# Self-attention: the sine part of the rotated queries added onto the cosine part by accumulating transfers

**Profiler page.** How to read it: one execution, slowest core, us unless ns; L and a number is a source line. 1 busy time by engine, 2 the same in 40 slices (tenths; PEclk the granted TensorE clock), 3 DMA queues, 4 the chain that set the end, 5 groups by cost and what they waited for, 6 DMA issues and landing times. The chain is left out here.

```text
span 1728.9 us, 38830 instructions
## 1 busy us (share of the span) xinstructions
PE 1538.6 (89%) x12491; PEld 884.8 (51%) x12491; DVE 1178.8 (68%) x2497; ACT 891.9 (52%) x1765; POOL 851.8 (49%) x960
## 2 busy tenths in 40 slices
PE   6999999999999999985888988888897897699998
PEld 3575757576666667561222323222233564466655
DVE  6758585766747574736778778788886885466643
ACT  4444445353535354443667767777775431355531
POOL 3342424251424334147576677677762677243464
PEclk9999999999999999996888889888998998899999
DMA  6000000000000000002333332332320122443278
GB/s 225 1 2 1 1 0 0 0 0 0 0 0 0 0 0 0 1 27 69 94 92 85 92 94 86 89 106 73 91 59 13 49 85 89 116 119 115 83 139 172
DMA packets 57640, 97.93 MB, mean 57 GB/s; under 512 B 7904, under 2 KB 42720, under 8 KB 57536
## 3 DMA queue, kind: packets, MB, share of 16 engines
q1 hardware_dynamic: 41216, 69.10, 13.6%
q0 software_dynamic: 15312, 27.44, 6.3%
q10 hardware_dynamic: 1024, 0.26, 0.1%
HBM read 69.09 MB, written 27.56 MB: 56 GB/s over the span
## 5 line engine op out<-in xcount | busy, mean ns | idle before, releaser
L970 DVE TENSOR_REDUCE b_mx<-b_bank 128x2 f32<-128x512 f32 x512 | 338.1, 689 | 100.2 <-PE b_bank L1034 96.6
L940 ACT ACTIVATE b_pr<-b_bank 128x512 f32<-128x512 f32 x512 | 294.0, 596 | 138.6 <-PE b_bank L1049 131.7
L1034 PE MATMUL b_bank<-b_kst,b_yst 32*128 32x256 f16 x1024 | 192.1, 300 | 82.6 <-POOL b_yst L843 28.6
L238 POOL TENSOR_TENSOR a_at<-a_a,a_at 128x512 f16<-128x512 f32 x128 | 147.5, 1163 | 220.6 <-ACT a_at L329 220.6
L415 DVE TENSOR_TENSOR a_qcs<-a_bank,a_tabq 128x512 f32<-128x512 f32 x256 | 162.1, 682 | 63.9 <-PE a_bank L107 63.3
L1049 PE MATMUL b_bank<-b_yst,b_kst 32*128 32x256 f16 x1024 | 191.9, 298 | 0.0
L1063 PE MATMUL b_bank<-b_pr,b_vst 128*32 128x256 f32 x2048 | 185.7, 439 | 1.2 <-ACT b_num L926 0.5
L1034 PEld LDWEIGHTS b_bank<-b_kst,b_yst 32*128 32x128 f16 x1024 | 55.7, 95 | 254.9 <-DVE b_mx L970 81.9
L107 PE MATMUL a_bank<-a_wh,a_at 128*128 128x256 f16 x512 | 139.6, 273 | 0.0
L105 PE MATMUL a_bank<-a_wh,a_at 128*128 128x256 f16 x512 | 139.6, 273 | 0.0
L106 PE MATMUL a_bank<-a_wl,a_at 128*128 128x256 f16 x512 | 139.6, 273 | 0.0
(11 more groups left out here) (213 smaller groups left out, 3923.7 us busy)
## 6 DMA issues: line engine op xcount, KB each, us to landing
b_c<-in_ctxS SPq DMA_DIRECT2D x32, 512.0 KB, 6.7
b_y<-y_rows SPq DMA_DIRECT2D x128, 96.0 KB
c_z<-z_slots SPq DMA_DIRECT2D x71, 132.0 KB
x_res<-y_parts POOLq DMA_DIRECT2D x16, 512.0 KB, 6.3
b_wst<-in_wC SPq DMA_DIRECT2D x14, 512.0 KB, 7.1
a_at<-in_wA SPq DMA_DIRECT2D x10, 512.0 KB, 6.4
x_res<-in_x SPq DMA_DIRECT2D x8, 512.0 KB, 8.6
y_rows<-b_y SPq DMA_DIRECT2D x32, 128.0 KB
```

Of the source, the lines that this page charges most:

```text
L238: nc.gpsimd.tensor_tensor(head_cols(aTl, kv, p), a32[:, p % 2], head_cols(aTh, kv, p), ALU.subtract).then_inc(a_lo, 1)
L940: nc.scalar.activation(pr[:, 4 * (t % 2) + ORDER[k], :], B[3 + TURN[t % 2][k]][:, :], ACT.Exp, scale=1.0 / (S_Y * S_C * float(np.sqrt(XD)) ...
L970: nc.vector.tensor_reduce(out=mx[:, t % 4, k::XJ].unsqueeze(2), in_=B[k % 2][:, :].rearrange("p (t l) -> p t l", t=2), axis=AX.X, op=ALU.m ...
L1034: ins = nc.tensor.matmul(B[k % 2][:, q * Q:(q + 1) * Q], yst[rows, r, h, q * P:(q + 1) * P], kst[rows, r, h * Q:(h + 1) * Q], start=True, ...
```

**Starting point.**

| | before |
|---|---|
| time, median of 3 runs | 1741.42 us (1740.45 to 1743.28) |
| profiled execution: its own time | 1730.71 us |
| profiled execution: its span | 1728.9 us |
| TensorE (PE) busy | 1538.6 us, 89% of the span |
| VectorE (DVE) busy | 1178.8 us, 68% |
| ScalarE (ACT) busy | 891.9 us, 52% |
| GpSimd (POOL) busy | 851.8 us, 49% |

**Computes.**

```python
q = (x @ Wq).reshape(B, L, H, HD)
k = (x @ Wk).reshape(B, L, HKV, HD)
...
q = q * cos + jnp.roll(q, shift=1, axis=-1) * sin
k = k * cos + jnp.roll(k, shift=1, axis=-1) * sin
...
attn = jnp.einsum('bhqd,bhkd->bhqk', q, k) / math.sqrt(HD)
attn = jax.nn.softmax(attn, axis=-1)
out = jnp.einsum('bhqk,bhkd->bhqd', attn, v)
```

**Modification.** The two query products are added before the scores. VectorE writes them as before; then `roll_q` lets GpSimd issue two accumulating transfers for each key/value head and group: 127 partitions of 8 KB of the sine part are added onto the cosine part one partition further down, and the last partition is added onto the first. `scores` has one product per tile and half instead of two, and waits for the transfers instead of for VectorE. The keys are transposed once instead of twice, the longer copy of the keys (and the small copy of its last column) is gone, and ScalarE copies half as many transposed keys. The order of the programs of TensorE, VectorE and GpSimd is rearranged: the first four query heads are projected ahead of the keys, and in each step both remaining query heads of the next key/value head are projected and rotated directly behind the scores.

```diff
+                def roll_q(kv):
+                    cos, sin = qCS[:, kv % 2, 0], qCS[:, kv % 2, 1]
+                    wait_apart(pool, SETUP, (q_rope, 16 * i + REP * kv + REP))
+                    pool.wait_ge(*SETUP)
+                    nc.gpsimd.dma_start(cos[1:P], sin[0:P - 1], accum_op=ALU.add).then_inc(q_roll[kv % 2], 16)
+                    nc.gpsimd.dma_start(cos[0:1], sin[P - 1:P], accum_op=ALU.add).then_inc(q_roll[kv % 2], 16)
...
+                roll_q(0)
                 for j in range(GT):
                     rotate_k(j)
+                roll_q(1)
                 normalise(0)
                 for kv in range(1, HKV - 1):
+                    roll_q(kv + 1)
                     out_lo(kv - 1, 0)
                     normalise(kv)
...
                 for kv in range(HKV - 1):
-                    rotate_q(REP * (kv + 1))
+                    rotate_q(REP * (kv + 1) + 2)
                     if kv:
                         pT_lo(kv - 1)
-                    rotate_q(REP * (kv + 1) + 1)
-                    if kv == 0:
-                        v_lo_part(1)
-                    rotate_q(REP * (kv + 1) + 2)
+                    rotate_q(REP * (kv + 1) + 3)
                     subtract_max(kv)
-                    row_sums(kv)
-                    rotate_q(REP * (kv + 1) + 3)
                     if kv == 0:
                         v_lo_part(2)
                         v_lo_part(3)
+                    row_sums(kv)
+                    if kv < HKV - 2:
+                        rotate_q(REP * (kv + 2))
+                        rotate_q(REP * (kv + 2) + 1)
...
-                    for b in range(2):
-                        for kv in range(2):
-                            for c in range(2):
-                                o = (2 * kv + c) * P
-                                ins = nc.tensor.transpose(B[4 + b][:, o:o + P], kext[:, j % 2, 2 * b + kv, c:c + HD], ident[:, :])
-                        ins.then_inc(k_tr, 1)
+                    for kv in range(HKV):
+                        ins = nc.tensor.transpose(B[4 + j % 2][:, kv * P:(kv + 1) * P], krot[:, j % 2, kv, :], ident[:, :])
+                    ins.then_inc(k_tr, 1)
...
                 def scores(kv):
-                    pe.wait_ge(q_rope, 16 * i + REP * kv + REP)
+                    pe.wait_ge(q_roll[kv % 2], 32 * (2 * i + kv // 2 + 1))
...
-                            for c in range(2):
-                                for s in range(2):
-                                    rows = slice(64 * s, 64 * s + 64)
-                                    ins = nc.tensor.matmul(B[2 + u][rows, pp * 256:(pp + 1) * 256], kT[:, p, kv, c, rows],
-                                                           qCS[:, kv % 2, c, :, p * P + 64 * s:p * P + 64 * s + 64], start=c == 0, stop=c == 1)
+                            for s in range(2):
+                                rows = slice(64 * s, 64 * s + 64)
+                                ins = nc.tensor.matmul(B[2 + u][rows, pp * 256:(pp + 1) * 256], kT[:, p, kv, rows],
+                                                       qCS[:, kv % 2, 0, :, p * P + 64 * s:p * P + 64 * s + 64], start=True, stop=True)
...
+                project_q(0)
+                project_q(1)
+                project_v(0)
+                project_q(2)
+                project_q(3)
+                project_v(1)
                 project_k(0)
                 project_k(1)
-                project_v(0)
                 project_k(2)
                 transpose_k(0)
-                project_v(1)
                 project_k(3)
                 transpose_k(1)
-                project_q(0)
-                project_q(1)
+                project_q(4)
                 transpose_k(2)
-                project_q(2)
-                project_q(3)
+                project_q(5)
                 transpose_k(3)
-                project_q(4)
-                project_q(5)
                 done = H - REP
                 for kv in range(HKV):
                     scores(kv)
                     if kv < HKV - 1:
                         project_q(REP * (kv + 1) + 2)
+                        project_q(REP * (kv + 1) + 3)
                     transpose_scores(kv)
```

More of the change, by code:

```diff
@@ L136, in block_a @@
         kmul = sb("a_kmul", [P, 2, 2, HKV, HD])
-        kext = sb("a_kext", [P, 2, HKV, HD + 1])
-        kT = sb("a_kt", [P, GT, HKV, 2, P])
+        krot = sb("a_krot", [P, 2, HKV, HD])
+        kT = sb("a_kt", [P, GT, HKV, P])
         V = sb("a_v", [P, 2, 2, GT, HKV * HD], F16)
@@ L156, in block_a @@
         k_mul, k_ext, k_tr, k_T, v_ok = sem("a_k_mul"), sem("a_k_ext"), sem("a_k_tr"), sem("a_k_t"), sem("a_v_ok")
-        k_wrap = sem("a_k_wrap")
+        q_roll = [sem(f"a_q_roll{n}") for n in range(2)]
         v_lo, p_T_lo, a_cp = sem("a_v_lo"), sem("a_p_t_lo"), sem("a_cp")
@@ L219, in rotate_k @@
                     if j >= 2:
-                        pool.wait_ge(k_tr, 8 * i + 2 * (j - 1))
+                        pool.wait_ge(k_tr, 4 * i + j - 1)
                     else:
[L222 to L226, removed]
+                        pool.wait_ge(k_tr, 4 * i)
+                    nc.gpsimd.tensor_tensor(krot[:, j % 2], kmul[:, j % 2, 0], kmul[:, j % 2, 1], ALU.add).then_inc(k_ext, 1)
+                def roll_q(kv):
[4 more added lines that the diff above has]
+                    nc.gpsimd.dma_start(cos[0:1], sin[P - 1:P], accum_op=ALU.add).then_inc(q_roll[kv % 2], 16)
                 def normalise(kv):
@@ L280, in copy_kT @@
                     act.wait_ge(s_mm, 8 * i)
-                    for b in range(2):
-                        act.wait_ge(k_tr, 8 * i + 2 * j + b + 1)
-                        nc.scalar.activation(kT[:, j, 2 * b:2 * b + 2].rearrange("p a c n -> p (a c n)"), B[4 + b][:, :], ACT.Copy).then_inc(k_T, 1)
+                    act.wait_ge(k_tr, 4 * i + j + 1)
+                    nc.scalar.activation(kT[:, j].rearrange("p a n -> p (a n)"), B[4 + j % 2][:, :], ACT.Copy).then_inc(k_T, 1)
                 def copy_scores(kv):
@@ L392, in multiply_k @@
                     if j >= 2:
-                        dve.wait_ge(k_wrap, 4 * i + j - 1)
+                        dve.wait_ge(k_ext, 4 * i + j - 1)
                     else:
-                        dve.wait_ge(k_wrap, 4 * i)
+                        dve.wait_ge(k_ext, 4 * i)
                     k = B[j % 2][:, :].rearrange("p (h d) -> p h d", h=HKV)
@@ L457, in late_weights @@
                             weight_lo(c)
+                for q in range(REP):
+                    rotate_q(q)
+                v_lo_part(0)
                 multiply_k(0)
                 multiply_k(1)
+                v_lo_part(1)
+                multiply_k(2)
                 late_weights(4)
-                multiply_k(2)
-                late_weights(5)
                 multiply_k(3)
[L465 to L468, removed]
+                late_weights(5, 6, 7, 8, 9)
+                rotate_q(REP)
+                rotate_q(REP + 1)
                 for kv in range(HKV - 1):
-                    rotate_q(REP * (kv + 1))
+                    rotate_q(REP * (kv + 1) + 2)
                     if kv:
                         pT_lo(kv - 1)
-                    rotate_q(REP * (kv + 1) + 1)
-                    if kv == 0:
-                        v_lo_part(1)
-                    rotate_q(REP * (kv + 1) + 2)
+                    rotate_q(REP * (kv + 1) + 3)
                     subtract_max(kv)
-                    row_sums(kv)
-                    rotate_q(REP * (kv + 1) + 3)
                     if kv == 0:
@@ L530, in project_k @@
                         pe.wait_ge(k_mul, 4 * i + j - 1)
+                    else:
+                        pe.wait_ge(q_rope, 16 * i + 3 + j)
                     project_tokens(j, 0, B[j % 2], k_proj)
@@ L539, in transpose_k @@
                     pe.wait_ge(k_ext, 4 * i + j + 1)
-                    if j >= 1:
-                        pe.wait_ge(k_T, 8 * i + 2 * j)
+                    if j >= 2:
+                        pe.wait_ge(k_T, 4 * i + j - 1)
                     else:
                         pe.wait_ge(p_T_lo, 8 * i)
-                    for b in range(2):
-                        for kv in range(2):
-                            for c in range(2):
-                                o = (2 * kv + c) * P
-                                ins = nc.tensor.transpose(B[4 + b][:, o:o + P], kext[:, j % 2, 2 * b + kv, c:c + HD], ident[:, :])
-                        ins.then_inc(k_tr, 1)
+                    for kv in range(HKV):
+                        ins = nc.tensor.transpose(B[4 + j % 2][:, kv * P:(kv + 1) * P], krot[:, j % 2, kv, :], ident[:, :])
+                    ins.then_inc(k_tr, 1)
                 def project_q(h):
@@ L553, in project_q @@
                         pe.wait_ge(w_lo, 3 + h // REP)
-                    if h < 2:
-                        pe.wait_ge(k_mul, 4 * i + 3 + h)
-                    else:
+                    if h in (REP, REP + 1):
```

(10 more changed lines are left out.)

**After the run.** Change in run time: +10.9%.

The changed kernel takes 1924.55 us (median of 4 runs, 1923.02 to 1936.84) against 1740.93 us before: ratio 1.1088, 95% interval 1.1037 to 1.114. It is slower by about 184 us, outside the predicted range and on the other side of the forecast.

The account below looks back on a forecast made before the run. TensorE was taken to bound the self-attention; per group 3.7 us saved by the fourth product and transposes, less 1.55 us over three transfer-bound steps, net 2.15 us, 17 us in all, rounded to 1726 us, range 1685 to 1785.

Parts of the forecast that it names:

- The removed work: Self-attention on TensorE: half of each score product and 16 key transposes go, 9.1 us a group, 73 us in eight groups.
- The way to the scores through the transfer: Self-attention, product start to next product through the transfer: steps of 13.8 us once and 15.1 us twice.
- the landing: Time for the 1 MB query transfer to land: about 9.1 us worked out, 8.2 us taken as an estimate.
- the pace: Sixteen 512 KB transfers followed each other at 3.4 us; used to extend 5.7 us for 512 KB to 1 MB.
- the forecast's own sum: Per group: three waiting steps 1.55 us longer, fourth product and transposes 3.7 us saved, net 2.15 us gained.
- The forecast's upper case: Transfer landing in 11 us instead of 8.2 us: kernel time about 1780 us.
- The new order: Rearranged programs of TensorE, VectorE and GpSimd: the prediction gave this no cost term of its own.
- The clock: TensorE's granted clock in the self-attention: the prediction had no term for a change in it.
- The rival of one DMA engine: 127 partitions through one DMA engine: 109 us of data per transfer, steps over 115 us, kernel about 4,900 us; chance 0.08.

**Why the prediction was wrong.**

**The main cause.** The forecast was 1726 us, 15 us faster than before; measured were 1924.55 us, 184 us slower. Nearly all of it lies in the self-attention. Relative to the kernel before, it gained 64 us from the halved score products and key transposes, lost 127 us by the rearranged order of the engines' programs, and lost another 127 us by the accumulating transfers on the way to the scores: -64 + 127 + 127 = 190 us, the measured 189.7 us (its last result is written at 959.5 instead of 769.8 us). The three numbers are from the ends of this stage in runs that add one thing after the other: old order with the halved work and no transfers, 705.7 us (1672.9 us in all, 0.9635 of before); new order with no transfers, 832.7 us (1798.4 us, 1.032); the full change, 959.5 us (1924.6 us, 1.1088). So two causes of equal size, in this sequence; the transfers were not tried in the old order. Runs without transfers leave the sine part of the queries out.

Each of the eight groups has four score products. A step is the time from the start of one to the start of the next; the rest of the group runs from the fourth to the first of the next group. The means from the second group on, in us:

| | first step | second | third | rest |
|---|---|---|---|---|
| before | 14.1 | 14.6 | 13.3 | 51.8 |
| old order, halved work, no transfers | 12.4 | 13.1 | 11.6 | 48.4 |
| new order, no transfers | 18.6 | 15.6 | 14.0 | 53.1 |
| the full change | 19.0 | 20.4 | 21.8 | 56.0 |
| the full change, additional matmuls in TensorE's waits | 19.1 | 20.2 | 20.9 | 52.6 |

**The removed work: right.** The forecast had 73 us for the halved products and transposes if nothing else ended last. With the old order and no transfers 64 us were measured. The removed work lay on the path.

**The way to the scores through the transfer: mis-sized.** The forecast put each step together from two parts: from the start of a product to the issue of the next transfer, 5.6 us in the first step and 6.9 us in the other two, and the landing, 8.2 us. Both were too small, the landing by more.

The landing was worked out from 512 KB that landed in 5.7 us at best and transfers that followed each other at 3.4 us. The 1016 KB landed after 11.7 us in the median, and the scores also wait for the transfer of the last partition, issued 0.57 us later and landing 11.9 us after its own issue, so about 12.5 us from the first issue. The term that failed is the pace: with the size halved the landing was 6.4 us, so each further 508 KB costs 5.3 us here and not 3.4. The pace had come from transfers out of memory in rows of 1 KB, several under way at once; which of these differences makes it 5.3 us was not tested. What was tested is the addition: a plain copy of the same bytes and rows landed in 6.7 us, and with it the stage ended at 844.9 us, 12.2 us later than with no transfers (one run). So the addition carries nearly all of the transfers' 127 us.

The Trainium skill (DMA: Bandwidth & Descriptors, "Rules for kernel authors") states that an accumulating DMA reads its destination and writes it later. The 11.7 us against the plain copy's 6.7 us fit that; no run here shows the read itself.

The way to the issue was 6.5, 8.1 and 9.6 us in the third group. With additional matmuls in TensorE's waits and its clock at 0.99 it was 6.5, 7.6 and 7.6 us, so what lies above these came with the fallen clock.

With 12.5 us for the landing alone, the forecast's own sum gives steps of 18.1 us once and 19.4 us twice, 14.5 us more than three of 14.15 us; less 3.7 us for the last product and the transposes, that is 10.8 us a group, 86 us in eight, and the time about 1827 us. With 6.5 and 7.6 us for the way to the issue too it is about 1846 us. That would have been the right side, but still nearly 80 us short; most of that is the rest of the group, for which the forecast took off the 3.7 us and which grew by 4.1 us. The forecast's upper case also misses its own terms: landing in 11 us gives about 1791 us by its sum and not 1780.

**The new order: left out.** The forecast put the rearrangement at nothing, without a reason, and looked only at the chain through the transfers. It is not free even where no transfer is waited for: 127 us. The order put the row sums of the first step behind the last low parts of the values, moved a projection that stood between the transposes of the scores and those of the probabilities to before them, and put the keys' products behind the rotations of four queries. TensorE's order is fixed in its program, and its waits grew: 55 us instead of 15 us for the division, 26 us instead of 2 us for the key products, 12 us instead of none for the low parts of the probabilities. With the row sums alone put back in front, in the new order without transfers, the stage ended 39 us earlier (793.5 instead of 832.7 us; 1767.3 us in all, 1.0187 of before) and the first step fell from 18.6 to 14.4 us in the mean; the other pieces are read from the waits and not tested one by one. In the first step the order and the transfers do not add: it takes 18.6 us without transfers and 19.0 us with them, since the transfer (6.5 us to its issue, 12.5 us to the scores) runs beside the other waits.

**The clock: left out.** The forecast took every matmul at its old duration. In the self-attention the granted clock fell from 1.00 to 0.90. In one first step TensorE sat idle 4.65 us, and then matmuls of 512 columns followed each other at 0.43 us instead of 0.215 us, the lower of the two levels (1.2 and 2.4 GHz). With over 700 useless matmuls set into the waits the clock of the stage was 0.99, and the stage ended 33.6 us earlier (1903.0 us in all, 1.0905 of before). By the table the first step gained nothing, the third 0.9 us, and the rest of the group 3.4 us: there, behind the last wait, the first matmuls had run at the lower level (the fourth product took 3.68 us in the third group instead of 1.95). The clock thus adds to the price of a wait, in what follows it; 33.6 us is what filling the waits gave back, net of what the useless matmuls cost.

**The rival of one DMA engine: refuted.** The forecast gave 0.08 to the 127 partitions going through one of sixteen engines, with 109 us per transfer. The landing of 11.7 us rules this out, and so does the DMA share: 0.46 of all sixteen engines over a step of 21 us that held about one transfer, where one engine alone could show at most 1/16, 0.06. Of the Trainium skill's two statements (DMA: Bandwidth & Descriptors, "Why a DMA increments its semaphore by 16 and not by 1"), that 127 partitions divide onto one engine and that some software-issued direct copies are spread on trn2 all the same, the trace agrees with the second.

**What to carry to other kernels.**

A change that rearranges the program of an engine with a fixed order has two prices: that of the new operation and that of the new order. Cost the order by listing, for each wait on the busy engine, what stood between producer and consumer before and what stands there now; here the order cost as much as the transfers. Price a transfer that has to land between two uses from one of the same kind and size: the pace of other, smaller transfers gave 8.2 us here for what took 12.5 us. Idle time that it leaves on TensorE may be paid again in the clock of the matmuls behind it.

**What the runs showed of the hardware that was not expected.**

- An accumulating transfer from SBUF to SBUF with only its 8 KB companion beside it landed after 6.4 us with 508 KB (rows of 4 KB) and after 11.7 us with 1016 KB (rows of 8 KB); a plain copy of the 1016 KB landed after 6.7 us.
- Filling TensorE's waits with matmuls whose results nobody reads made the kernel faster: ratio to before 1.0905 instead of 1.1088, granted clock of the stage 0.99 instead of 0.90.
